# The value product taken by blocks of keys for all queries at once, with the turned weights in one buffer

**Profile.** The page is one execution under the profiler, slowest core; times in us unless marked ns, Lnnn a source line. Parts: engine busy times, 40 slices in busy tenths (PEclk is TensorE's granted clock), DMA queues, the critical chain, the costliest instruction groups (busy, mean ns, idle before and its releaser), DMA issues.

```text
span 821.5 us, 24195 instructions
## 1 busy us (share of the span) xinstructions
PE 803.2 (98%) x8552; PEld 760.6 (93%) x8552; DVE 667.3 (81%) x2509; ACT 522.1 (64%) x1612; POOL 466.3 (57%) x1245
## 2 busy tenths in 40 slices
PE   7999999999999999999999999999999999999988
PEld 5988999888889899999999999999999999999977
DVE  6898786888687888878788897878888878887875
ACT  5555454445645786775767677677766767677572
POOL 6823112203226776676757667666676756667653
PEclk9999999999999999999999999999999999999999
DMA  8510011000002223222232212223222232212210
GB/s 306 227 34 1 1 66 65 1 1 1 1 14 45 45 47 57 49 49 40 45 54 50 53 34 46 45 50 56 41 51 37 45 55 44 60 34 48 42 41 28
DMA packets 101338, 41.22 MB, mean 50 GB/s; under 512 B 91745, under 2 KB 98401, under 8 KB 100577
## 3 DMA queue, kind: packets, MB, share of 16 engines
q1 hardware_dynamic: 98896, 38.89, 20.4%
q10 hardware_dynamic: 2320, 0.79, 0.4%
HBM read 14.47 MB, written 4.19 MB: 23 GB/s over the span
## 4 chain that ended last, share of the span: by engine, by line
PE 89%; DVE 4%; issue 2%; ACT 2%; POOL 2%; DMA 1%; ACTq 0%; POOLq 0%; DVEq 0%
PE bank L492 59%; PE bank L684 17%; PE bank L706 9%; PE bank L556 1%; POOL par L1723 1%; PE bank L566 1%; PE bank L606 1%; PE bank L509 1%; DVE QA L1490 1%; DVE PT L1524 1%; ACT SM L973 1%; DVE SM L1502 1%; PE bank L580 0%; DMA QT<-QA 0%; PE bank L631 0%
## 5 line engine op out<-in xcount | busy, mean ns | idle before, releaser
L1884 POOL TENSOR_SCALAR SM<-SM,stb 128x32 f32<-128x32 f32 (+7 forms) x512 | 194.7, 398 | 100.2 <-DVE stb L1509 96.7
L973 ACT ACTIVATE SM<-SM,stb 128x32 f32<-128x32 f32 (+7 forms) x512 | 206.1, 404 | 61.7 <-DVE stb L1502 58.0
L684 PE MATMUL bank<-KT,QT 128*128 128x192 f32 (+7 forms) x1024 | 166.9, 306 | 5.0 <-DVE stb L1502 4.8
L684 PEld LDWEIGHTS bank<-KT,QT 128*128 128x128 f32 x1024 | 146.9, 190 | 9.2 <-DVE stb L1502 5.9
L1502 DVE CUSTOM_DVE_ANT_0 SM<-bank,CONST 128x32 f32<-128x32 f32 (+7 forms) x512 | 126.6, 298 | 35.2 <-PE bank L684 32.2
L492 PE MATMUL bank<-yh,wq_lo 128*128 128x256 f32 x512 | 148.2, 289 | 0.2 <-DVE QA L1490 0.2
L492 PE MATMUL bank<-yl,wq_hi 128*128 128x256 f32 x512 | 144.1, 281 | 0.0
L492 PE MATMUL bank<-yh,wq_hi 128*128 128x256 f32 x512 | 144.0, 281 | 0.0
L1524 DVE STREAM_TRANSPOSE PT<-SM 128x384 f32<-128x384 f32 (+3 forms) x256 | 115.6, 480 | 22.9 <-PE bank L706 22.9
L492 PEld LDWEIGHTS bank<-yh,wq_lo 128*128 128x128 f32 x512 | 96.6, 189 | 0.4 <-DVE QA L1490 0.4
L492 PEld LDWEIGHTS bank<-yl,wq_hi 128*128 128x128 f32 x512 | 96.6, 189 | 0.0
(11 more groups left out here) (207 smaller groups left out, 1986.1 us busy)
## 6 DMA issues: line engine op xcount, KB each, us to landing
QT<-QA SPq DMA_DIRECT2D x248, 64.0 KB, 2.2
C<-KV SPq DMA_DIRECT2D x256, 16.0 KB, 1.8
out<-fo SPq DMA_DIRECT2D x32, 128.0 KB, 2.0
X<-in_x SPq DMA_DIRECT2D x7, 512.0 KB, 10.9
stage<-in_wqn SPq DMA_DIRECT2D x2, 1024.0 KB, 9.6
stage<-in_wo SPq DMA_DIRECT2D x2, 1024.0 KB, 5.1
stage<-in_w1t SPq DMA_DIRECT2D x4, 256.0 KB, 5.3
stage<-in_w2t SPq DMA_DIRECT2D x2, 512.0 KB, 6.9
```

The source lines that it names most:

```text
L684: i = e.matmul(sbank[n % 2][:, at], Q[:, p, q, :, :].rearrange("p h c -> p (h c)"), KT[b % 3][:, p, 0:32 * q + 32], start=True, stop=True)
L973: i = e.activation(M[:, at], M[:, at], ACT.Exp, bias=S[:, 0, j:j + 1], scale=-1.0, accum_out=S[:, 1, j:j + 1])
L1884: i = e.tensor_scalar(P[:, at], P[:, at], S[:, 2, j:j + 1], 1.0, ALU.mult, ALU.mult)
```

**Timings so far.**

| what | value |
|---|---|
| median of 3 executions | 824.03 us (823.12 to 824.19) |
| the profiled execution, first to last instruction | 821.5 us |
| TensorE weight loads busy | 760.6 us (93%) |
| VectorE busy | 667.3 us (81%) |
| ScalarE busy | 522.1 us (64%) |
| GpSimd busy | 466.3 us (57%) |
| instructions | 24195 |

**Reference program.**

```python
# second layer, cut
xn = layernorm(x)
q = (xn @ Wq).reshape(B, S, 16, 192)            # 128 plain + 64 rotated
c_kv, k_rope = split(xn @ Wkv_a)                # 64 latents, 64 rotated
c_kv = c_kv * rsqrt(mean(c_kv**2) + eps) * kv_norm_w
k, v = from c_kv @ Wkv_b                        # per head
attn = softmax(where(causal, q k^T / sqrt(192), lowest))
s = (attn @ v) @ Wo
g = silu(xn @ base_w^T + base_b + 2 * gated_lora(xn))
x = x + s * g
```

**Modification.** All queries of a batch are multiplied at once for each block of keys: eight rounds per batch, where there were four for the lower queries and eight for the upper ones. For that both halves of the turned weights lie in one buffer, PT. A quarter of each of its four parts (keys 128 to 255 against queries 0 to 127) is never written or read, since the mask forbids it. Both latent buffers C4, the gate sum z1 and one of the two gate buffers w1b move into these quarters, so their shapes change, and the second batch's latents wait for the end of the first layer (`after_l0`) instead of its MLP (`after_mlp`). The last batch is done in two parts, as before: queries 0 to 191, then 192 to 255.

```diff
--- before.py
+++ after.py
@@ -135,7 +135,7 @@
 
 
 
-ALL_PARTS, FIRST_PARTS, LAST_PARTS = ((0, 0, 4), (1, 0, 4)), ((0, 0, 4), (1, 0, 2)), ((1, 2, 4),)
+ALL_BLOCKS, FIRST_BLOCKS, LAST_BLOCKS = (0, 8), (0, 6), (6, 8)
 
 
 
@@ -264,16 +264,16 @@
         yl.append(sb("yl2", [128, 2, T], F32R, l1))
         KT.append(sb("KT2", [128, 2, T], F32, l1))
 
-        C4 = [sb(f"C4{i}", [128, 8, 64], F32, l1) for i in range(2)]
-
-
-
-        PT = [sb(f"PT{i}", [128, 4, 4 * i + 4, 4, 32], F32, l1) for i in range(2)]
+
+
+        PT = sb("PT", [128, 4, 8, 8, 32], F32, l1)
+        spare = [PT[:, i, 4:8, 0:4, :].rearrange("p k q c -> p k (q c)") for i in range(4)]
+        C4 = spare[0:2]
         oh = [sb(f"oh{i}", [128, 8, 128], F32R, l1) for i in range(2)]
         ol = [sb(f"ol{i}", [128, 8, 128], F32R, l1) for i in range(2)]
         fo = [sb(f"fo{i}", [128, D], F32, l1) for i in range(2)]
-        z1 = sb("z1", [128, 2, D], F32, l1)
-        w1b = [sb(f"w1b{i}", [128, 2, D], F32, l1) for i in range(2)]
+        z1 = spare[2]
+        w1b = [spare[3], sb("w1b1", [128, 4, 128], F32, l1)]
         l1.close()
 
         PS = ctx.enter_context(nc.psum_tensor("bank", [128, 8, 512], F32))
@@ -448,13 +448,15 @@
             def spread(b):
 
                 w.wait_ge("kvw", b + 1)
-                if b < 2:
+                if b == 0:
                     after_mlp(w)
+                elif b == 1:
+                    after_l0(w)
                 else:
                     w.wait_ge("pv", b - 1)
                 for i in range(4):
                     for k in range(4):
-                        e.dma_start(C4[b % 2][32 * i:32 * i + 32, k:k + 5:4, :],
+                        e.dma_start(C4[b % 2][32 * i:32 * i + 32, k // 2:k // 2 + 3:2, 64 * (k % 2):64 * (k % 2) + 64],
                                     KV[b % 2][32 * k:32 * k + 32, :, 0:64]).then_inc(SEM[f"c{b % 2}"], 16)
 
             place(e, w, 0, 0, (0, 1))
@@ -685,27 +687,27 @@
                                  start=True, stop=True)
                 i.then_inc(SEM["s"], 1)
 
-            def l1_pv(b, parts, units):
-
-
+            def l1_pv(b, blocks, units):
+
+                first, end = blocks
                 C = C4[b % 2]
                 w.wait_ge("pt", UNITS * b + units)
                 w.wait_ge(f"c{b % 2}", 256 * (b // 2 + 1))
                 for i in range(4):
                     free_shared("v", 4 * b + i)
-                if parts == LAST_PARTS:
+                if blocks == LAST_BLOCKS:
 
                     w.wait_ge("otl", 4 * b + 2)
-                for qt, q0, q1 in parts:
-                    for kb in range(4 * qt + q1):
-                        q = max(q0, kb - 4 * qt)
-                        for i in range(4):
-                            rows_ = slice(32 * i, 32 * i + 32)
-                            sums = jof("v", 4 * b + i).rearrange("p (u t) -> p u t", u=2)
-                            for half in range(2):
-                                j = e.matmul(sums[64 * half:64 * half + 64, :, 128 * qt + 32 * q:128 * qt + 32 * q1],
-                                             C[rows_, kb, :], PT[qt][rows_, 2 * half:2 * half + 2, kb, q:q1, :],
-                                             start=(kb == 0), stop=(kb == 4 * qt + q1 - 1), skip_group_check=True)
+                for kb in range(end):
+                    q = max(first, kb)
+                    at = slice(64 * (kb % 2), 64 * (kb % 2) + 64)
+                    for i in range(4):
+                        rows_ = slice(32 * i, 32 * i + 32)
+                        sums = jof("v", 4 * b + i).rearrange("p (u t) -> p u t", u=2)
+                        for half in range(2):
+                            j = e.matmul(sums[64 * half:64 * half + 64, :, 32 * q:32 * end],
+                                         C[rows_, kb // 2, at], PT[rows_, 2 * half:2 * half + 2, kb, q:end, :],
+                                         start=(kb == 0), stop=(kb == end - 1), skip_group_check=True)
                 j.then_inc(SEM["pv"], 1)
 
             def l1_out(k):
@@ -803,9 +805,9 @@
                 for qt in range(2):
                     if (d := due("V", n, qt)) is not None and (qt or d == NB - 1):
                         if d < NB - 1:
-                            l1_pv(d, ALL_PARTS, UNITS)
+                            l1_pv(d, ALL_BLOCKS, UNITS)
                         else:
-                            l1_pv(d, LAST_PARTS if qt else FIRST_PARTS, UNITS if qt else FIRST_DONE)
+                            l1_pv(d, LAST_BLOCKS if qt else FIRST_BLOCKS, UNITS if qt else FIRST_DONE)
                 for u in Q0_AT.get(n, ()):
                     l1_q(0, u)
                 if b + 1 < NB:
@@ -1464,13 +1466,13 @@
                                 MT[:, :, :].bitcast(F32), ALU.subtract).then_inc(SEM["mtl"], 1)
 
             def gate_sum(b):
-                bb = VEC[:, 0:D].unsqueeze(1).broadcast_to([128, 2, D])
+                bb = VEC[:, 0:D].rearrange("p (j n) -> p j n", j=2).unsqueeze(1).broadcast_to([128, 2, 2, 128])
                 w.wait_ge("lo", b + 1)
                 if b == 0:
                     after_l0(w)
                 w.wait_ge("w1", b)
-                e.tensor_tensor(z1[:, :, :], jof("lo", b)[:, :].rearrange("p (t d) -> p t d", t=2), bb,
-                                ALU.add).then_inc(SEM["z1"], 1)
+                e.tensor_tensor(z1[:, :, :].rearrange("p (t j) n -> p t j n", t=2),
+                                jof("lo", b)[:, :].rearrange("p (t j n) -> p t j n", t=2, j=2), bb, ALU.add).then_inc(SEM["z1"], 1)
 
             def weigh(b):
                 w.wait_ge("th1", b + 1)
@@ -1520,7 +1522,7 @@
                 for p, q, at in pairs[::2]:
                     k = q + 2
                     src = SM[n % 5][:, at:at + 64 * k].rearrange("p (q k c) -> p q k c", q=2, c=32)
-                    dst = PT[q // 4][:, 2 * h + p, 0:k, q % 4:q % 4 + 2, :].rearrange("p k q c -> p q k c")
+                    dst = PT[:, 2 * h + p, 0:k, q:q + 2, :].rearrange("p k q c -> p q k c")
                     i = e.transpose(dst, src)
                 i.then_inc(SEM["pt"], 1)
 
@@ -1539,8 +1541,10 @@
                     after_l0(w)
                 else:
                     w.wait_ge(f"out{k % 2}", 16 * (k // 2))
-                e.scalar_tensor_tensor(fo[k % 2][:, :], jof("o", k)[:, 0:256], 0.5, w1b[k // 2 % 2][:, k % 2, :],
-                                       ALU.mult, ALU.mult).then_inc(SEM["ob"], 1)
+                half = slice(2 * (k % 2), 2 * (k % 2) + 2)
+                e.scalar_tensor_tensor(fo[k % 2][:, :].rearrange("p (j n) -> p j n", j=2),
+                                       jof("o", k)[:, 0:256].rearrange("p (j n) -> p j n", j=2), 0.5,
+                                       w1b[k // 2 % 2][:, half, :], ALU.mult, ALU.mult).then_inc(SEM["ob"], 1)
 
             def go(thread, steps=1000):
                 for _ in range(steps):
```

**Outcome.** Change in run time: -0.4%.

The changed kernel takes 819.46 us (median of 5, 819.3 to 820.57) beside 823.12 us of the kernel before (median of 5, 822.46 to 824.19). The ratio is 0.996, with a 95% interval of 0.9949 to 0.9971: 3.7 us faster, with 2.4 to 4.2 us as the interval.

What follows compares the result with a forecast made beforehand. TensorE, busy for 98% of the span, was taken to bound the kernel. About 0.5 us for each of 15 batches (7.5 us) plus 0.4 us, less 0.9 us, made it about 7 us faster: 817 us, between 812.5 and 822.5 us.

Steps and rivals of the forecast that it cites:

- TensorE bounds the kernel, so what the block sheds reaches the end: Value product: TensorE is busy 98% of the span, so nearly all time shed by its matmul blocks shortens the kernel.
- The eight small tiles run side by side: Value product steps: tiles overlap, a record streams 0.81 to 0.83 ns a column, 427 ns a step at 256 columns.
- The strongest way to be slower: Wide value product steps: tiles no longer overlap fully, each block takes 0.3 us more, 829 us; chance of slower 0.09.
- Narrow steps meet a floor of 18.6 ns a record: Narrow value product steps: issue limits each to 298 ns, so a clean block goes from 4.35 to 4.12 us.
- Many blocks take more, and most of that goes: Value product blocks with issue gaps, one at 4.89 us: most excess goes, about 0.5 us saved per batch in all.
- The first part of the last batch falls from 3.11 to 2.87 us: Last batch's value product: ten steps become six, saving about 0.4 us with gaps.
- 0.9 us come back as waits on VectorE: VectorE, working at 81%, used the block to catch up, so 0.9 us of the total 7.9 us gain is taken off.
- The second latent load waits for a point that is past by then: Second latent load: it waits for the first layer's end, already past; other moved buffers keep their waits and bytes.

**Why the kernel became faster, and where the prediction was right or wrong.**

The main cause: the same product is issued in 1024 fewer matmul records and as many fewer weight loads, on the engine that sets the end. Here a block is the value product of one batch: twelve steps and 192 records before, eight steps and 128 records after; 15 are full, and the last batch's is done in two parts. Between the first and the last block the change took 4.26 us away, in two nearly equal parts and a rest of 0.14 us in the last batch. One part, 2.03 us, is 0.135 us for each of the 15 full blocks (4.28 to 4.145 us). The other, 2.10 us, is stalls: the kernel before used up its instructions in the dense block faster than the next 16 KB piece of program arrived, and TensorE stood still for 0.44 to 0.65 us in the second half of four blocks (3, 7, 9 and 11, counted from 0). No block stalls after the change. The timed gain is 3.7 us, from 823.12 to 819.46 us. With the wide rounds split in two again (192 records a block), and all else as changed, the kernel took 822.84 us beside 823.61 us of the kernel before (ratio 0.9997, interval 0.9983 to 1.0012). With the old order in the new buffers it took 823.68 us (1.0001, interval 0.9984 to 1.0018). So how many matmuls carry the same columns is what makes the gain, and the buffers add none.

That the stalls are a matter of instruction supply is shown by four things. They moved to other blocks, and left all four old ones, when 128 small instructions were put ahead of the program (one run; there they were 0.02 to 0.32 us in full blocks and 1.37 us in the last batch). They lie at a fixed count of instructions: in blocks 7, 9 and 11 the gap follows records 172, 181 and 190 in the kernel before, and also with the wide rounds split and with little streaming, though the steps ahead of these records differ. They grew from 0.44 to 0.65 us to 1.06 to 1.93 us when the same 192 records had less to stream (64 columns in every step but the two widest), so that instructions were used faster. And the times of the fetches fit. In the kernel before, in blocks 3, 7, 9 and 11, the records went on 2.34, 2.44, 2.42 and 2.42 us after the start of a packet on the instruction queue. Block 5 would have needed its piece at about record 162 (where it stalled with less streaming), 3.7 us into the block, but the packet had started at 1.06 us, early enough: it took 4.28 us. With less streaming, that record came due earlier and block 5 stalled until 2.42 us after its packet.

Whether the changed kernel is free of stalls because its blocks need less, or partly because its pieces end at luckier places, was not separated: no run shifted its instructions. Two numbers speak for the first. One piece is 128 records with their weight loads. In an undisturbed block of the kernel before, the 128 records up to record 172 take 2.9 us, as an estimate from the starts of its steps; after the change 128 records are the whole block and take 4.145 us. But with little streaming the eight steps took 2.27 us, less than the 2.3 us and more from a packet's start until the records went on, and only block 0 was longer, by 0.15 us, so there the places of the pieces helped.

This bears on the Trainium skill, page "Runtime: NRT & Kernel Launch", section "Instruction fetch mechanics": the program is fetched in 16 KiB blocks of 256 instructions through a DMA queue of the sequencer's own, and crossing a boundary is "mostly hidden". The trace agrees with the size (60 and 68 packets of 16,384 bytes), and with "mostly" in eleven of the 15 full blocks before the change. In the four others a boundary cost 0.44 to 0.65 us, and with little streaming up to 1.93 us.

The prediction said 817 us, 7 us faster. It was right on the direction and on the mechanism in outline, and about twice too high on the size. Its outline, that issue gaps inside the blocks would go, named no cause for the gaps; the fetching of the program was found only in the runs. Point by point:

- *TensorE bounds the kernel, so what the block sheds reaches the end.* Right: 4.27 us were shed in the blocks, and the distance from first to last block fell by 4.26 us. It has a limit: with little streaming in the eight steps the full blocks were 28.0 us shorter than in the changed kernel, and the distance only 22.0 us.
- *The eight small tiles run side by side, a column streams in 0.81 to 0.83 ns, and wide rounds keep this.* Right, but for a hundredth. The changed kernel's trace has 432 ns for a step of 256 columns and 751 ns for one of 448 columns (0.84 ns a column and record, with two records a tile one behind the other). The strongest way to be slower, tiles that no longer overlap in wide steps, didn't happen. The Trainium skill, page "TensorE: Matmul & The Clock Gate", section "Part 3: Packing small matmuls — row/col tiling", says the same, that matmuls at different tile positions run at once, about 4 ns apart; in the changed kernel's wide steps the starts of the eight are 6.7 ns apart.
- *Narrow steps meet a floor of 18.6 ns a record, so an undisturbed block falls from 4.35 to 4.12 us.* This is the first step that failed. The 4.35 us were the busy time with the last record's tail, and all that was left after the wide steps was shared equally over the narrow ones. In fact steps of 192 and 128 columns can run at the pace of streaming (325 and 218 ns). With little streaming, four further steps cost 0.57 us, 8.9 ns a record. The saving is 0.135 us a block, not 0.23.
- *Many blocks take more, and most of that goes, about 0.5 us for every block in all.* The term was the largest and was mis-sized. The stalls were there, and all of them went, but only four blocks of 15 had one. They were worth 2.10 us, where some 4 us had been put down (0.5 us a block less the 0.23 us above, 15 times). One disturbed block out of the two whose rows were read was taken for the common case.
- *The first part of the last batch falls from 3.11 to 2.87 us, and with gaps it gains 0.4 us.* The sum was wrong and the floor again too high. By the prediction's own terms its six steps of 384 to 64 columns add up to 640 + 533 + 427 + 320 + 2 x 298 = 2.52 us, not 2.87. That is near the measured 2.54 us; the ten steps took 2.68 us instead of 3.11, so the gain was 0.14 us.
- *0.9 us come back as waits on VectorE.* Wrong: VectorE's own waits for the value product fell from 22.9 to 18.6 us, and TensorE's waits for VectorE at the scores stayed at 4.8 us.
- *The second latent load waits for a point that is past by then.* Right as far as the time shows: with the old order and the new waits the kernel took 823.68 us, as before. In the traces that load began at 287.5 us before and 289.0 us after, no more than the 1.45 us by which the whole program ran late.

Not settled is what makes up the 0.135 us in each undisturbed block. Step by step, 0.05 us lie in the four rounds that were merged. 0.09 us lie in the last three steps of the block, which have the same widths in both kernels (192, 128 and 64 columns: 365, 254 and 337 ns before, 325, 219 and 326 ns after). Why those steps are slower behind more instructions wasn't tried.

**What to carry to other kernels.**

When the bounding engine runs a dense stretch of short instructions, count them, and not the columns alone: look at the stretch in all its repetitions, find gaps that no engine and no wait explains, and hold them against the packets of the instruction queue. Fewer and wider instructions then pay, even where the streamed columns stay the same; padding at the start only moved the stalls here. A gap seen in one repetition is priced by how often it occurs: its length times its count, never as an average guessed from a single block.

**What the runs showed of the hardware.**

- TensorE's records went on 2.29 to 2.64 us after the start of the packet of a 16 KB piece, in all stalls over 0.4 us of full blocks in four of the kernels (before, split rounds, old order in new buffers, twelve steps with little streaming). The one long stall outside them, in the last batch of the kernel with 32 small matmuls ahead, ended 2.72 us after its packet's start. The packet itself took 0.9 to 1.5 us.
- Stalls of this kind differ between executions. Block 3 lost 0.54, 0.30 and 0.05 us in three kernels with the same number of instructions ahead of it, and the start of its fetch lay anywhere from 1.17 to 1.66 us into the block.
- Semaphore waits whose value had long been reached were not free on TensorE: 128 of them in a block, which the profile counts as 64 instructions, made it 4.0 to 4.3 us longer at the full clock, 62 to 67 ns for each one counted.
- The clock granted before the first value product decides over more than a microsecond. With 3.4 us at the lower level there, it began at 299.7 to 300.4 us (four kernels), with 6.8 us at 301.1 and 301.6 us, and with 13.7 us at 306.6 us. The last of these ran 32 matmuls more, so not all of its 6.9 us is the clock's. One kernel had no lower level there and began at 299.7 us all the same.
- The lower level was granted for 3.4 us right behind each of two blocks in which TensorE had stood still for 1.9 us (twelve steps with little streaming); behind the 0.4 to 0.7 us stalls of the other kernels it stayed at the upper one.
